# Eight-stage transformer step: every normalisation's inverse root as a power on GpSimd

**Profile.** How to read it: one execution, slowest core, us unless ns; L and a number is a source line. 1 busy time by engine, 2 the same in 40 slices (tenths; PEclk the granted TensorE clock), 3 DMA queues, 4 the chain that set the end, 5 groups by cost and what they waited for, 6 DMA issues and landing times. The chain is left out here.

```text
span 547.6 us, 8879 instructions; the slowest of 8 cores (538.4 to 547.6 us)
## 1 busy us (share of the span) xinstructions
PE 433.9 (79%) x3233; PEld 365.6 (67%) x3233; DVE 371.1 (68%) x816; ACT 228.5 (42%) x365; POOL 191.9 (35%) x168
## 2 busy tenths in 40 slices
PE   5979797599999973005999998977779798799786
PEld 5979796479899963003366577766567576588776
DVE  5276987646666634336899978797458995747594
ACT  1215312156566640002655542485258562343342
POOL 3305900444444225771200003498000664100590
PEclk9568898699999995555999997989999899999797
DMA  7991002022223411113860000000491910000820
GB/s 160 323 308 65 0 1 78 19 51 58 64 55 64 49 35 38 52 52 101 289 238 1 2 2 1 1 1 0 124 309 49 247 54 0 2 1 5 237 72 10
DMA packets 22474, 44.07 MB, mean 80 GB/s; under 512 B 3624, under 2 KB 13680, under 8 KB 20384
## 3 DMA queue, kind: packets, MB, share of 16 engines
q1 hardware_dynamic: 20160, 38.85, 23.5%
q0 software_dynamic: 2272, 4.66, 4.7%
HBM read 39.63 MB, written 3.87 MB: 79 GB/s over the span
## 5 line engine op out<-in xcount | busy, mean ns | idle before, releaser
L486 PE MATMUL PS<-identf 128*128 128x128 f32 x410 | 58.4, 307 | 6.4 <-PEq L295 3.4
L486 PEld LDWEIGHTS PS<-identf 128*128 128x128 f32 x410 | 56.5, 222 | 7.9 <-issue 7.7
L930 POOL DMA_INDIRECT RB<-l0f_xn_rows,RB x39 | 37.0, 949 | 49.5 <-PE PS L938 40.9
L1035 DVE TENSOR_TENSOR l0f_hid_rest<-PS,l0f_hid_high 128x512 fp32r<-128x512 f32 x39 | 27.0, 691 | 32.4 <-ACT l0f_hid_high L1015 32.3
L2142 POOL TENSOR_TENSOR RW<-RW,RD 128x512 f32<-128x512 f32 x15 | 23.0, 1557 | 70.8 <-DMA RD<-l2f_kept 36.8
L968 PE MATMUL PS<-l0f_parts,l0f_hid_high 128*128 x156 | 41.4, 300 | 1.3 <-DVE l0f_hid_rest L1035 1.2
L1091 POOL DMA_INDIRECT RD<-l0f_y_rows,RB x32 | 30.2, 943 | 31.9 <-DMA l0f_y_rows<-RB 18.4
L969 PE MATMUL PS<-l0f_parts,l0f_hid_rest 128*128 x156 | 38.1, 279 | 0.0
L1398 PE MATMUL PS<-ctxT,RC 128*128 128x512 f32 x2 | 2.0, 1124 | 41.7 <-PEq L1153 41.7
L1804 POOL TENSOR_TENSOR RB<-RW 128x1024 f32<-128x1024 f32 x16 | 30.9, 1961 | 6.7 <-ACT RW L1776 6.7
L968 PEld LDWEIGHTS PS<-l0f_parts,l0f_hid_high 128*128 128x128 f32 x156 | 29.3, 188 | 2.2 <-issue 2.2
(11 more groups left out here) (451 smaller groups left out, 1282.1 us busy)
## 6 DMA issues: line engine op xcount, KB each, us to landing
l0f_y_rows<-RB SPq DMA_DIRECT2D x39, 64.0 KB
l0f_whole<-in_w SPq DMA_DIRECT2D x1, 2048.0 KB, 13.4
l0f_whole<-in_w_row SPq DMA_DIRECT2D x1, 2048.0 KB, 20.4
RA<-in_wg SPq DMA_DIRECT2D x2, 1024.0 KB, 17.0
RA<-in_wu SPq DMA_DIRECT2D x2, 1024.0 KB, 19.1
RA<-in_wd SPq DMA_DIRECT2D x2, 1024.0 KB, 21.8
RC<-in_wg SPq DMA_DIRECT2D x2, 1024.0 KB, 10.7
RB<-in_wu SPq DMA_DIRECT2D x2, 1024.0 KB, 13.3
```

The source lines that it names most:

```text
L486: pe.matmul(k.PS[:, bank, 0:P], k.identf[:], k.identf[:], start=True, stop=True)
L930: pool.indirect_dma_start(out=self.XG[n % self.RING], out_offset=None, in_=self.xn_rows, in_offset=bass.IndirectOffsetOnAxis(ap=z.index_u[ ...
L1035: dve.tensor_tensor(self.HL[n % 2], self.hid_bank(n), self.HH[n % 2], ALU.subtract).then_inc(self.hl_ready, 1)
```

**Old kernel.**

| | before |
|---|---|
| median of 3 runs | 549.96 us (547.49 to 550.67) |
| the profiled execution's own time | 549.43 us |
| its span on the slowest core (core 2) | 547.6 us |
| spans of the eight cores | 538.4 to 547.6 us |
| PE busy | 433.9 us (79%) |
| DVE (VectorE) busy | 371.1 us (68%) |
| ACT (ScalarE) busy | 228.5 us (42%) |
| POOL (GpSimd) busy | 191.9 us (35%), 168 instructions |

**Task.**

```python
x = x + _L0_xattn_ref(_layernorm(x, axis=-1), ...)   # similarity attention
x = x + _L0_ffn_ref(_layernorm(x, axis=-1), ...)     # 8 experts, top 2
x = x + _L1_xattn_ref(_layernorm(x, axis=-1), ...)
x = x + _L1_ffn_ref(_layernorm(x, axis=-1), ...)     # product keys; has a batch norm inside
x = x + _L2_xattn_ref(_layernorm(x, axis=-1), ...)
x = x + _L2_ffn_ref(_layernorm(x, axis=-1), ...)
x = x + _L3_xattn_ref(_layernorm(x, axis=-1), ...)   # ends in a layer norm of its own
x = x + _L3_ffn_ref(_layernorm(x, axis=-1), ...)

# inside _L1_ffn_ref
mean, var = x.mean(axis=0), x.var(axis=0)
xn = (x - mean) * jax.lax.rsqrt(var + EPS) * bn_gamma + bn_beta
# at the end of _L3_xattn_ref
return (out - mu) * jax.lax.rsqrt(var + EPS) * ln_gamma + ln_beta
```

**Modification.** The square root on ScalarE and the reciprocal on VectorE become one GpSimd instruction, `tensor_tensor(..., ALU.pow)` with a tile of -0.5. VectorE now adds eps and scales by 1/D itself. All hand-placed loads of the Sqrt table go. In the product-key layer `prep.gpsimd` is cut in two, and the batch norm's power stands between the halves. The cut diff:

```diff
-        self.root = sb("root", [P, TPB])
+        self.root = sb("root", [P, NT])
@@ norm_vector
     own.mark(dve.tensor_scalar(mean, mean2, 0.5, None, ALU.mult))
-    own.settle(dve.scalar_tensor_tensor(difsq, dif, D / 4.0, dif, ALU.mult, ALU.mult))
+    own.mark(dve.tensor_scalar(m2, m2, 1.0 / D, EPS, ALU.mult, ALU.add))
+    own.settle(dve.scalar_tensor_tensor(difsq, dif, 0.25, dif, ALU.mult, ALU.mult))
     dve.tensor_tensor(var, difsq, m2, ALU.add).then_inc(nm.var_ready, 1)
     if between:
         between()
-    dve.wait_ge(nm.std_ready, 1)
-    own.settle(dve.reciprocal(rstd, std))
+    dve.wait_ge(nm.rstd_ready, 1)
...
+def norm_root(pool, k, nm):
+
+    pool.wait_ge(nm.var_ready, 1)
+    pool.tensor_tensor(k.mom[:, 7, :], k.mom[:, 4, :], k.root[:], ALU.pow).then_inc(nm.rstd_ready, 1)
...
 def norm_scalar(act, k, nm, first=None, high=None):
-    act.wait_ge(nm.var_ready, 1)
-    act.activation(k.mom[:, 6, :], k.mom[:, 4, :], ACT.Sqrt, bias=k.eps[:, 0:1],
-                   scale=1.0 / D).then_inc(nm.std_ready, 1)
@@ similarity_attention, gpsimd
             constants(pool, k, own)
+            norm_root(pool, k, nm)
             sorting_constants(pool, k, own)
@@ sorted_experts, scalar (the same line goes at the end of six other blocks or parts)
             f.scalar(act)
-            act.preload_act_table(ACT.Sqrt)
             cb.scalar(act)
@@ OwnNorm
         for t in range(OT):
-            dve.bn_aggr(self.aggr[:, t, :], k.stats[:, t, :]).then_inc(self.var_ready, 1)
+            own.mark(dve.bn_aggr(self.aggr[:, t, :], k.stats[:, t, :]))
+        own.wait()
+        dve.tensor_scalar(self.std, self.aggr[:, :, 1], EPS, None, ALU.add).then_inc(self.var_ready, 1)
         if between:
             between()
-        dve.wait_ge(self.std_ready, 1)
-        own.settle(dve.reciprocal(self.rstd, self.std))
+        dve.wait_ge(self.rstd_ready, 1)
...
-    def root(self, act):
-        act.wait_ge(self.var_ready, OT)
-        act.activation(self.std, self.aggr[:, :, 1], ACT.Sqrt, bias=self.k.eps[:, 0:1]).then_inc(self.std_ready, 1)
+    def root(self, pool):
+        pool.wait_ge(self.var_ready, 1)
+        pool.tensor_tensor(self.rstd, self.std, self.k.root[:, 0:OT], ALU.pow).then_inc(self.rstd_ready, 1)
@@ Prepared
-    def gpsimd(self, pool, own):
+    def fold_weights(self, pool, own):
         k, wq = self.k, self.wq
         own.mark(pool.memset(self.V, 0.0))
...
         pool.tensor_copy(wq[:, :, 0], k.cols[:, at:at + 8]).then_inc(self.folded, 1)
 
+    def gpsimd(self, pool, own):
+        k = self.k
         at, _ = COLS["bk3"]
         pool.wait_ge(self.kt_stored, 1)
@@ product_keys, vector
-            dve.bn_aggr(mv, bn[:, 0:6 * NB]).then_inc(bn_var, 1)
-            dve.wait_ge(bn_std, 1)
-            own.settle(dve.reciprocal(brstd[:, 0:1], bstd[:, 0:1]))
+            own.settle(dve.bn_aggr(mv, bn[:, 0:6 * NB]))
+            dve.tensor_scalar(bstd[:, 0:1], mv[:, 1:2], EPS, None, ALU.add).then_inc(bn_var, 1)
+            dve.wait_ge(bn_rstd, 1)
@@ product_keys, scalar
-            act.wait_ge(nm.var_ready, 1)
-            act.activation(k.mom[:, 6, :], k.mom[:, 4, :], ACT.Sqrt, bias=k.eps[:, 0:1],
-                           scale=1.0 / D).then_inc(nm.std_ready, 1)
             prep.store_projections(act)
             act.wait_ge(nm.xt_turned, 1)
             act.activation(k.XT[:, 0:S], PS[:, 0, 0:S], ACT.Copy).then_inc(nm.xt_ready, 1)
-            act.wait_ge(bn_var, 1)
-            act.activation(bstd[:, 0:1], mv[:, 1:2], ACT.Sqrt, bias=k.eps[:, 0:1]).then_inc(bn_std, 1)
@@ product_keys, gpsimd
             k.clear_last(pool)
-            prep.gpsimd(pool, Tally(pool, gps))
+            norm_root(pool, k, nm)
+            pool_own = Tally(pool, gps)
+            prep.fold_weights(pool, pool_own)
+            pool.wait_ge(bn_var, 1)
+            pool.tensor_tensor(brstd[:, 0:1], bstd[:, 0:1], k.root[:, 0:1], ALU.pow).then_inc(bn_rstd, 1)
+            prep.gpsimd(pool, pool_own)
@@ attention_2, silu_experts, attention_3, last_experts: the root moves from scalar to gpsimd
             k.clear_last(pool)
+            nm.root(pool)
...
-            nm.root(act)
```

More of the change, by code:

```diff
@@ L187, in __init__ @@
         self.var_ready = k.sem(f"{name}_var_ready")
-        self.std_ready = k.sem(f"{name}_std_ready")
+        self.rstd_ready = k.sem(f"{name}_rstd_ready")
         self.xn_ready = k.sem(f"{name}_xn_ready")
@@ L1513, in __init__ @@
         self.k, self.bank = k, bank
-        self.var_ready, self.std_ready = k.sem(f"{name}_var_ready"), k.sem(f"{name}_std_ready")
+        self.var_ready, self.rstd_ready = k.sem(f"{name}_var_ready"), k.sem(f"{name}_rstd_ready")
         self.xn_ready, self.turned = k.sem(f"{name}_xn_ready"), k.sem(f"{name}_turned")
@@ L1678, in product_keys @@
     vec, gps = s("vector"), s("gpsimd")
-    bn_var, bn_std, bn_ready = s("bn_var"), s("bn_std"), s("bn_ready")
+    bn_var, bn_rstd, bn_ready = s("bn_var"), s("bn_rstd"), s("bn_ready")
     z_ready, z_stored = s("z_ready"), s("z_stored")
@@ L2506, in _ @@
             pool.tensor_tensor(heads(SS[0]), heads(SS[0]), over(rec[0], 2, C), ALU.mult).then_inc(normed[0], 1)
+            post.root(pool)
         @block.vector
@@ L2552, in _ @@
                 act.activation(PT[t], turn_ps[t], ACT.Copy).then_inc(p_stored, 1)
-            act.preload_act_table(ACT.Sqrt)
-            post.root(act)
         @block.tensor
```

**Outcome.** Change in run time: +1.6%.

| | before | after |
|---|---|---|
| median | 550.32 us (4 runs) | 558.66 us (555.60 to 559.43, 4 runs) |
| ratio to before | | 1.0159, 95% interval 1.0097 to 1.0221 |
| span, slowest core of the profiled execution | 547.6 us (core 2) | 556.3 us (core 4) |
| DVE busy | 371.1 us | 369.6 us |
| ACT busy | 228.5 us | 216.2 us |

What follows compares the result with a forecast made beforehand. The prediction took a chain of eight stages, VectorE's moments, root and row scaling with TensorE waiting, as the bound. 550.0 + 2 - 0.3 + 1.5 + 0.5 less 1 us gave near 552.5, predicted as 552 us, range 547 to 557.

Steps and rivals of the forecast that it cites:

- the price of the power: In the norms, on GpSimd: 0.3 us for two columns, 0.6 to 1.0 us for sixteen, about 2 us more for all ten.
- the freed moments: In the norms' moments on VectorE: GpSimd's preparations begin after the root and no longer stall them, 1 us back.
- the power lies on the path: In each of eight stages VectorE waits for the root before scaling rows for TensorE; the change acts on little of it.
- The stall moved to the scaling of rows: After the root: GpSimd's preparations stall the scaling of rows instead of the moments, a shift of about zero.
- the bias and masking jobs behind the batch norm's power: In the product-key stage: GpSimd's jobs wait for the power near 346.5 us, about 4.5 us of work, 1.5 us lost.
- the jobs lie in front of the sixteen additions: In the product-key stage: about 4.5 us of GpSimd work lies before the additions that pace the stage.
- they stall three small VectorE operations: In the product-key stage: the operations making the batch norm's scale and shift can each be stalled by about 1 us.
- The hoped-for earlier batch norm: In the product-key stage: an earlier batch norm gives back up to 1.3 us.
- The constants behind the first root: At the first norm: the constants after the first root cost 0.5 us more.
- Table loads of ScalarE: On ScalarE: table loads disappear but mostly lay in its idle time, perhaps 0.3 us back in all.
- The way to 547 us: Other side: 0.2 us powers, 1 us saved before row scaling in each of two stages, loads gone; faster had chance 0.13.

**Why the prediction was wrong.**

**The main cause is the length of the power on GpSimd.** A power of 16 columns takes 2.92 us, of two 0.70, of one 0.57, and VectorE waits for each. With all ten replaced by products of the same shape in the same place (0.19 to 0.21 us each) the kernel took 1.0011 (0.9946 to 1.0077) of the time before, against 1.0159 (1.0097 to 1.0221) with the powers. With the wide ones issued twice it took 1.0341 (1.0199 to 1.0482). The second cause is the order of GpSimd's jobs in the product-key stage, which was still 2.3 us longer than before with the products, and 0.3 us shorter than before once these jobs also stood ahead of the batch norm's root.

**The side was right, the size was not.** The forecast was 552 us with a range of 547 to 557, slower by some 2 us; measured were 558.66 us, 8.7 us slower than the 549.96 it started from. The chance for slower was put at only 0.40.

**The step that failed is the price of the power.** It was estimated from a 0.19 us copy as 0.3 us for two columns and 0.6 to 1.0 us for sixteen, with 2 us for all ten together. Measured are 0.70 and 2.92 us. The gap from the first operation on the moments to the first scaled row grew by 2.4 us in the sorted experts, 0.9 in attention 1 and 0.8 in product keys, and by 5 x 0.46 = 2.3 us in the narrow norms: 6.4 us, where the sum had 2 for the powers less 1 for the freed moments. Not all of it reached the end: in product keys the batch norm's moments came only 0.3 us later. The estimate took a cheap operation's fixed cost and a guess for its growth; the growth is most of it, (2.92 - 0.57) / 15 = 0.16 us a column.

**That the power lies on the path held, with one exception.** In the first block VectorE later waits for the experts' weights. That wait shrank from 12.8 to 9.8 us (medians of the eight cores) as the root came 2.4 us later, and the stage didn't lengthen (63.4 to 62.3 us, within the spread of its cores).

**The moments freed from GpSimd's job: right in kind, too small in size.** The prediction gave back 1 us for them. The last addition of the product-key norm fell from 1.78 to 0.17 us, and in attention 1 two operations beside a clear fell from 1.7 and 1.8 us, overlapping, to 0.2 each. So about 1.6 us came back in each, and the gap grew by only 0.8 and 0.9 us there and not by 2.4. The stall moved to the scaling of rows as forecast: in attention 1 it grew from 4.2 to 5.5 us. In product keys, where the scaling had been stalled before too, it fell from 5.7 to 6.9 us, by core, to 5.75.

**The product-key stage: one of two mechanisms held, and the size was too small.** The prediction counted 1.5 us for the bias and masking jobs behind the batch norm's power. It named two ways: the jobs lie in front of the sixteen additions, and they stall three small VectorE operations by up to 1 us each. The first did not act: on the slowest core GpSimd was done with the jobs and idle for 1.90 us when the first addition started, waiting for ScalarE's scores. The second did. The three took 0.97 to 0.99 us instead of 0.16, 2.4 us in all. The Trainium skill says in "GPSIMD Engine Reference", section "Key points", that GpSimd shares its SBUF interfaces with VectorE and that VectorE instructions with two SBUF inputs contend; the 0.16 and 0.99 us of one and the same two-input operation agree. The stage grew by 3.8 us (55.5 to 59.3). The hoped-for earlier batch norm did not come: its moments stood 12.7 us after the stage's start instead of 12.5. With products the stage took 57.8 us, and with products and these jobs first 55.2 us, so the order has a price of 2.6 us once the power is short. With the power kept and the jobs first it took 58.5 us, and 57.9 and 58.0 on the two cores with a granted clock of 0.88: a late root pushes the rows' scaling against the same jobs (8.27 us instead of 5.75), so most of the stall only moves.

**A cost that wasn't in the sum: TensorE's clock.** On the slowest core TensorE had no work for 3.06 us before the batch norm's score products, its granted clock in that stretch was 0.66, and four products took 3.43 us. Before, they took 1.98 us on all eight cores; after, 3.2 to 3.8 us on seven of them, and 1.98 on the one that had waited 2.29 us. With products in the place of the powers it was 2.8 to 3.7 us on five cores and 1.98 on three; with the jobs first as well, and with the powers and the jobs first, it was 1.88 to 1.98 on all eight, after waits of at most 1.4 us. So the lower clock came with the stalled small operations. Not all of the 1.2 to 1.8 us by which the products were longer counts. From the batch norm's last moments to the first of the sixteen additions it was 4.0 us before; after, 6.7 us on the core whose products took 1.98 us, and 7.1 to 7.7 on the other seven. That leaves 0.4 to 0.95 us for the clock and 2.7 for the stalls and the longer root. The length of the wait alone doesn't decide the level: with the wide power twice, five cores waited 2.4 to 2.8 us and still took 1.98 us; on these the 28 transposes just before the wait had taken 4.1 to 4.5 us, against 3.3 or 3.4 on the twelve cores, of the changed kernel and of the one with products, whose score products took 2.8 us or more. The Trainium skill, "TensorE: Matmul & The Clock Gate", section "What's actually happening", describes a gate that passes fewer pulses of the 2.4 GHz source when the engine was little busy; that the level fell behind these waits agrees.

**The smaller terms.** The constants behind the first root were to cost 0.5 us; no cost of theirs shows: the first scaling of rows took 4.23 us instead of 4.19. Table loads of ScalarE, 0.3 us back in the forecast, were not isolated. The way to 547 us, a power of only 0.2 us, is what the kernel with products shows; even there, no gain over before is resolved. The prediction's terms add up to 552.7 us, which it rounded to 552.5 and then to 552.

**What to carry to other kernels.**

An operation that no row of the profile shows has no price, and the neighbour's fixed cost is no stand-in for it: estimate fixed cost and cost per column apart, and let the range hold the case in which the second is large. Before a small operation is moved to another engine, ask what waits for it and what that engine runs next beside the waiting one: here GpSimd's next job held a one-column operation for 0.8 us. A reordering pays only where the operation it frees is the one that ends last; the same edit was worth 2.6 us with a short root and about 1 us with a long one.

**What the runs showed of the hardware.**

GpSimd's power costs about 0.4 us and 0.16 us for each column of 128 float32 values (0.57, 0.70 and 2.92 us for 1, 2 and 16 columns), where a product of the same shapes costs 0.192, 0.193 and 0.214 us, almost nothing per column. And a VectorE operation with two SBUF inputs that starts beside a GpSimd addition of 512 columns waits nearly its whole length: 0.97 to 0.99 us for work of 0.16 us, three times in a row, since each time the next addition starts before the next small operation does. Without GpSimd's additions beside them the same three take 0.16 us each.
